# Carried-state products issued as a pair over three state buffers, and another order of work at the end of the scan

## The edit

State is kept in three buffers instead of two, so that an update waits for the product before the last one that read the state. TensorE issues both `carried` products of a tile one behind the other, after the next tile's transposes and the turn of the last gated tile. ScalarE squares the gated tile before its copies. At the last tile GpSimd takes `norm(4)` ahead of `rms_scale(2)`, and the normalised rows of the second feed-forward are transposed and split, and its first hidden product is formed, before the last `output`. The packed head is in both kernels; the diff has all that changes.

```diff
--- before.py
+++ after.py
@@ -126,7 +126,7 @@
 
         decayT, endT, hopT = sb("decayT", [P, 4 * P]), sb("endT", [P, CPS, HEADS]), sb("hopT", [P, HOPS, HEADS])
         bT, cb, xs, xd = sb("bT", [P, 2, DS]), sb("cb", [P, 2, P]), sb("xs", [P, 2, DI]), sb("xd", [P, 2, DI])
-        state, state_new = sb("state", [P, 2, DI]), sb("state_new", [P, DI])
+        state, state_new = sb("state", [P, 3, DI]), sb("state_new", [P, DI])
         y_scan, y_skip, yg, yg_sq = [sb(n, [P, DI]) for n in ("y_scan", "y_skip", "yg", "yg_sq")]
         ygT = sb("ygT", [P, XB, P])
         ss, rms = sb("ss", [P, 2]), sb("rms", [P, 2, 2])
@@ -316,11 +316,12 @@
             nc.gpsimd.tensor_tensor(hopT[:, :, :], endT[:, 0:HOPS, :], endT[:, 1:CPS, :], ALU.mult).then_inc(s_hopT, 1)
             skip(0)
             for n in range(TILES):
+                if n == TILES - 1:
+                    norm(4)
                 if n >= 1:
                     rms_scale(n - 1)
                 if n < TILES - 1:
                     skip(n + 1)
-            norm(4)
             rms_scale(TILES - 1)
             norm(5)
             ffn_scale(2)
@@ -510,14 +511,15 @@
                 silu(i, 1)
             nc.scalar.preload_act_table_set("gelu_and_others")
             for n in range(TILES):
+                if n >= 1:
+                    squared(n - 1)
                 if n < TILES - 1:
                     copies(n + 1)
                 if n >= 1:
                     turned(n - 1)
-                    squared(n - 1)
+            high(4)
             squared(TILES - 1)
             turned(TILES - 1)
-            high(4)
             gelu(2, 0)
             top(2, 0)
             gelu(2, 1)
@@ -810,11 +812,11 @@
                     grown = ps_grown[0]
                 else:
                     dve.wait_ge(s_state, c)
-                    nc.vector.tensor_tensor(state_new[:, :], ps_grown[c % 2], state[:, c % 2, :], ALU.add).then_inc(s_add, 1)
+                    nc.vector.tensor_tensor(state_new[:, :], ps_grown[c % 2], state[:, c % 3, :], ALU.add).then_inc(s_add, 1)
                     dve.wait_ge(s_add, c)
-                    since(dve, s_carried, c - 1)
+                    since(dve, s_carried, c - 2)
                     grown = state_new[:, :]
-                nc.vector.tensor_tensor(heads(state[:, (c + 1) % 2, :]), heads(grown), wide(hopT[:, c, :]), ALU.mult).then_inc(s_state, 1)
+                nc.vector.tensor_tensor(heads(state[:, (c + 1) % 3, :]), heads(grown), wide(hopT[:, c, :]), ALU.mult).then_inc(s_state, 1)
 
             def scanned(n):
                 dve.wait_ge(s_carried, 2 * n + 1)
@@ -858,8 +860,8 @@
                     normed(4)
                 scanned(n)
                 gate(n)
+            rest(4)
             residual(TILES - 2)
-            rest(4)
             residual(TILES - 1)
             stats(5)
             hidden(2, 0)
@@ -1146,7 +1148,7 @@
                 n, rows = c // 2, slice((c % 2) * Q, (c % 2 + 1) * Q)
                 if c > 0:
                     pe.wait_ge(s_state, c)
-                    nc.tensor.matmul(ps_out[n % 2][rows, :], xc[:, CCB, c * Q:(c + 1) * Q], state[:, c % 2, :], start=False, stop=True,
+                    nc.tensor.matmul(ps_out[n % 2][rows, :], xc[:, CCB, c * Q:(c + 1) * Q], state[:, c % 3, :], start=False, stop=True,
                                      skip_group_check=(n == 0)).then_inc(s_carried, 1)
 
             def within(n):
@@ -1183,11 +1185,11 @@
             pe.wait_ge(s_wout, XB)
             within(0)
             for n in range(TILES):
-                carried(2 * n)
                 if n < TILES - 1:
                     prepare(n + 1)
                 if n >= 1:
                     turn(n - 1)
+                carried(2 * n)
                 carried(2 * n + 1)
                 if n == 0:
                     pe.wait_ge(s_flag, 1)
@@ -1198,10 +1200,10 @@
                     output(n - 1)
             pe.wait_ge(s_state, HOPS)
             warm(WARM6, ps_s)
+            turn_rows(4)
             turn(TILES - 1)
-            turn_rows(4)
+            hidden(2, 0)
             output(TILES - 1)
-            hidden(2, 0)
             hidden(2, 1)
             hidden(2, 2)
             project(2, 0)
```

## The computation

```python
def block(x):                                  # x: 512 tokens x 256, one sequence per core
    x = x + 0.5 * ffn(layernorm(x), w_fc, w_proj)
    x = x + mamba(layernorm(x))                # below
    x = x + 0.5 * ffn(layernorm(x), w_fc, w_proj)
    return x

def ffn(x, w_fc, w_proj):                      # weights ternarized; 256 -> 1024 -> 256
    h = gelu(layernorm(x) @ ternary(w_fc).T)
    return layernorm(h) @ ternary(w_proj).T

def mamba(u):                                  # d_inner 512, d_state 128, 64 heads of 8
    z, xBC, dt = split(u @ in_proj_w.T)
    x, B, C = split(silu(causal_conv4(xBC) + conv_b))
    dt = softplus(dt + dt_bias);  A = -exp(A_log)
    # state_t = exp(dt*A) * state_(t-1) + dt * x_t B_t ;  y_t = C_t . state_t
    y = chunked_scan(x, dt, A, B, C) + x * D
    yg = y * silu(z)
    return (yg * rsqrt(mean(yg*yg) + 1e-5) * norm_weight) @ out_proj_w.T
```

## The kernel as it stood

| what | before |
|---|---|
| median of 3 runs (lowest to highest) | 129.39 us (128.41 to 129.46) |
| time of the profiled execution | 129.13 us |
| its span, slowest core (all cores) | 127.3 us (124.1 to 127.3) |
| busy share of the span: TensorE, VectorE, ScalarE, GpSimd | 83%, 68%, 50%, 19% |
| granted TensorE clock, mean of each core | 0.935 to 0.988 |
| from 63.5 to 87.5 us (most of the scan), TensorE and VectorE busy | 22.5 and 19.3 of 24.0 us |
| from 101.0 to 119.0 us (second feed-forward), TensorE busy | 17.5 of 18.0 us |

### Its profile

The page is one execution under the profiler, slowest core; times in us unless marked ns, Lnnn a source line. Parts: engine busy times, 40 slices in busy tenths (PEclk is TensorE's granted clock), DMA queues, the critical chain, the costliest instruction groups (busy, mean ns, idle before and its releaser), DMA issues. The chain is left out here.

```text
span 127.3 us, 1725 instructions; the slowest of 8 cores (124.1 to 127.3 us)
## 1 busy us (share of the span) xinstructions
PE 106.1 (83%) x577; PEld 68.8 (54%) x577; DVE 87.1 (68%) x215; ACT 63.9 (50%) x122; POOL 23.8 (19%) x42
## 2 busy tenths in 40 slices
PE   5365988899987979999999989989919989999700
PEld 2022656688864848844433335425518769888400
DVE  0077399957878799999929899699192365459750
ACT  4017849974392765899595041140314098566000
POOL 2022000000433260041334006023402020004030
PEclk9999999999999999999999999999985599999996
DMA  2999991000000000000000000000000000000211
GB/s 48 232 288 331 321 310 81 0 5 0 3 3 0 5 0 0 0 0 0 0 0 0 0 0 5 3 0 0 0 0 0 0 0 5 0 0 0 90 52 43
DMA packets 1453, 5.81 MB, mean 46 GB/s; under 512 B 160, under 2 KB 800, under 8 KB 928
## 3 DMA queue, kind: packets, MB, share of 16 engines
q1 hardware_dynamic: 1296, 5.59, 14.1%
q10 hardware_dynamic: 144, 0.07, 0.2%
HBM read 5.13 MB, written 0.52 MB: 44 GB/s over the span
## 5 line engine op out<-in xcount | busy, mean ns | idle before, releaser
L357 ACT ACTIVATE g<-ps_a,fc_s 128x512 f32<-128x512 f32 x14 | 9.5, 681 | 13.8 <-PE ps_a L961 13.8
L603 DVE SCALAR_TENSOR_TENSOR g_parts<-g,fc_s,g_parts 128x512 f16<-128x512 f32 x16 | 11.7, 748 | 4.2 <-ACT g_parts L362 4.2
L1003 PE MATMUL ps_q<-ones_f 128*128 128x512 f16 x26 | 10.6, 556 | 4.1 <-DMA ident_sb<-in_ident 2.8
L959 PE MATMUL ps_a<-xhi,w_fc_tern 128*128 128x256 f16 x56 | 13.3, 278 | 0.3 <-DVE w_fc_tern L676 0.3
L961 PE MATMUL ps_a<-xlo,w_fc_tern 128*128 128x256 f16 x56 | 13.2, 277 | 0.0
L362 ACT ACTIVATE g_parts<-g,fc_s 128x512 f16<-128x512 f32 x16 | 11.5, 721 | 0.5
L274 POOL TENSOR_TENSOR g_rstd<-g_eps,neg_half 128x2 f32<-128x2 f32 x4 | 3.2, 805 | 40.2 <-DVE g_eps L627 40.2
L1173 PE MATMUL ps_c<-tail_sb,ygT 128*128 128x256 f32 x32 | 9.8, 457 | 0.0
L574 DVE BATCH_NORM_STATS2 xstat<-x 128x6 f32<-128x256 f32 x12 | 4.5, 418 | 6.5 <-DMA x<-in_u 6.4
L1173 PEld LDWEIGHTS ps_c<-tail_sb,ygT 128*128 128x128 f32 x32 | 6.8, 225 | 3.6 <-issue 1.5
L991 PE MATMUL ps_p<-w_proj_tern,g_parts 128*128 128x257 f16 x64 | 8.4, 274 | 0.0
(11 more groups left out here) (182 smaller groups left out, 231.7 us busy)
## 6 DMA issues: line engine op xcount, KB each, us to landing
w_in_raw<-in_w_in SPq DMA_DIRECT2D x1, 1344.0 KB, 16.5
tail_sb<-in_tail SPq DMA_DIRECT2D x1, 1042.0 KB, 17.7
w_fc_raw<-in_w_fc SPq DMA_DIRECT2D x1, 1024.0 KB, 9.6
w_proj_raw<-in_w_proj SPq DMA_DIRECT2D x1, 1024.0 KB, 12.6
x<-in_u SPq DMA_DIRECT2D x1, 512.0 KB, 5.6
out<-x SPq DMA_DIRECT2D x4, 128.0 KB, 2.3
ident_sb<-in_ident ACTq DMA_DIRECT2D x1, 64.0 KB, 6.5
```

What stands on the lines that cost most here:

```text
L357: nc.scalar.activation(g[:, i % 3, :], hidden_bank(r, j), ACT.Gelu, scale=fc_scale).then_inc(s_gelu, 1)
L603: nc.vector.scalar_tensor_tensor(pair_view(glo, r, j), halves(g[:, i % 3, :]), g_scale, pair_view(ghi, r, j), ALU.mult, ALU.subtract).then ...
L959: nc.tensor.matmul(bank[:, b * HALF:(b + 1) * HALF], w_fc_tern[:, k, cols], xhi[STAGE[u]][:, k, tok], start=(k == 0), stop=False)
L1003: nc.tensor.matmul(bank, ones_f16[:, :], ones_f16[:, :].unsqueeze(1).to_broadcast([P, 4, P]), start=True, stop=True)
```

## Timing with the edit

Change in run time: -4.2%.

The changed kernel takes 123.06 us (median of 4 runs, 122.64 to 123.31) against 128.90 us (128.16 to 129.46). The ratio is 0.958, with a 95% interval of 0.954 to 0.963: 5.8 us less.

What follows compares the result with a forecast made beforehand. VectorE and TensorE nearly fill the scan, then one chain leads into a TensorE-bound second feed-forward. Gains of 1.4, 2.0, 0.9 and 0.4 us sum to 4.7; with little clock gain and a similar holdback: 124.8 us, range 122.7 to 127.0.

Steps and rivals of the forecast that it cites:

- Carried products that run together: Scan, tiles 1 to 3: the pair saves about 1.0 us of TensorE each; VectorE then limits, so 1.4 us counted, not 3.
- The third buffer takes away the state's wait: Scan: a third state buffer removes the state's wait; no size of its own given beside the 1.4 us.
- Moving the normalisation's power ahead in GpSimd's queue takes 2.0 us off: End of scan: normalisation waits 2.70 us for a 0.70 us power queued behind the RMS scale; moved ahead, 2.0 us go.
- Transposes into the wait (0.9 us): Before the last gate: the four transposes of the normalised rows move into TensorE's 2.77 us wait, about 0.9 us off.
- the first hidden product ahead of the output product (0.4 us): Second feed-forward's start: this order fills the hand-over to ScalarE, about 0.4 us off.
- The half clock behind the last gate: Slowest core, 5.9 us at granted clock 0.50: up to 2.9 us more if the shorter wait avoids it; little counted.
- the 4.7 us of the sum: Total expected from the scan, the normalisation's power, the transposes and the first hidden product; little clock gain counted.
- The account that it all was clock: Forecast for the kernel before with fillers, not the main prediction: 123 to 124 us if clock were the whole gain.
- The prediction's way to a slower kernel: Scan: pair waits for second state, tiles hand over later, 4.7 us lost, half clock adds 2.9: about 132 us; slower 0.02.

## Afterwards

### Why the prediction was right in time and in part wrong in its reasons

The time forecast was 124.8 us with a range of 122.7 to 127.0; 123.06 us were measured. Two sizes in it were wrong and partly offset each other, so that the time came this near is in part luck: the order of work was counted 0.7 us too high, and the clock, worth about 2 us, was hardly counted. The main cause of the gain is that the second feed-forward starts sooner: its first projection starts 33.62 us behind the first product of the scan instead of 37.58 us at full clock. That is 4.0 us from order: 1.4 from the scan and 1.9 from the wait of the normalisation up to the last turn, 0.7 behind it. About 2 us more come on the slowest core from a stretch at half clock that is gone.

- **Carried products that run together: right.** In tiles 2 and 3 both took 1.08 us where one had taken 1.07 us (in tile 1, where the second state came late, 1.30 us), and the wait of VectorE for the next tile's transposes (1.04 us) went. The prediction counted 1.4 us up to the last gate; with the old order of the scan and two buffers put back the last turn came 1.38 us later and the kernel took 124.37 us. The Trainium skill ("TensorE: Matmul & The Clock Gate", "The mechanism" of its Part 3) says that products placed on different parts of the array overlap; this trace agrees, with the 1.08 us for two products of 64 columns each.
- **The third buffer takes away the state's wait: right.** With the pair kept and two state buffers the kernel took 123.98 us, with 0.95 us of wait in one tile.
- **Moving the normalisation's power ahead in GpSimd's queue takes 2.0 us off: size right, but the gain does not hang on this move.** VectorE's wait for the power fell by 1.9 us (2.70 to 0.81). But with only this move undone the kernel took 123.20 us, the same. The power stood behind an RMS scale that was itself late, because ScalarE squared the gated tile only after a copy that waits for TensorE's turn of that tile. Rows of the kernel before, slowest core (the power started at 91.40 us):

```profile
89.26 0.17 DVE L582 TENSOR_SCALAR xvar<-xmv 128x2 f32<-128x2 f32 x1
89.32 0.60 ACT L505 ACTIVATE ygT<-ps_q 128x512 f32<-128x512 f32 x1 [4.45 <-PE ps_q L1165]
89.81 0.62 ACT L500 ACTIVATE yg_sq<-yg 128x512 f32<-128x512 f32 x1
...
90.61 0.19 POOL L283 TENSOR_SCALAR rms<-ss 128x1 f32<-128x1 f32 x1 [3.39 <-ACT yg_sq L500]
```

The change relieves this wait in three places: the turn now comes ahead of both carried products, the square ahead of the copies, the power ahead of the scale. With the square and the power put back and the pair's order kept, only 0.73 us of wait returned, so the reordered scan by itself takes off the other 1.2 us. With the old scan and the square and the power as changed, the wait was 0.81 us, so those two take off all 1.9 us without it. That the power's move alone would have done it in the kernel before was not run; the rows speak for it, since the variance was ready 2.0 us before the power started. The prediction read the last link of the queue and not why the link before it was late.

- **Transposes into the wait (0.9 us) and the first hidden product ahead of the output product (0.4 us): 1.3 us counted, 0.7 us measured** (6.69 us from the last turn, the transposes of the last gated tile, to the first projection before, 5.99 us after; that old order put back alone cost 0.68 us at full clock). The 0.9 us is near what the transposes take where the clock has dropped (0.89 us on the slowest core of the kernel with the old order behind the last gate); at full clock they took 0.60 us. The hand-over cost TensorE a wait of 0.31 us ahead of the output product, not 0.4 us. And the sum left out VectorE's queue. ScalarE's part of the first hidden product ends at 95.59 us, but VectorE starts its own at 97.57 us. It stands behind a residual that had waited 2.57 us for the output product and behind the statistics of the last rows, and TensorE waits 0.85 us for it, against 0.51 us before. That another order of VectorE's queue would get this back is read from the trace, not tried.
- **The half clock behind the last gate: seen, but sized too small.** The prediction put its price at up to 2.9 us on the slowest core and counted little of it, since other cores seemed not much faster. That step failed: six of eight cores had fallen, so nearly every core that could be the slowest paid. With nothing but filler products in the wait, the kernel before took 126.65 us against 128.73 us, all eight cores at full clock. Order (4.0 us) and clock (about 2 us) add up to the 5.8 us measured within 0.2; the 4.7 us of the sum lay 0.7 above what order gave.

The account that it all was clock is ruled out by the kernel before with the fillers: 3.6 us remained between it and the changed kernel. The prediction's way to a slower kernel, the pair delaying each tile, did not show: in tiles 2 and 3 TensorE had to wait for neither state, and in tile 1 the pair lasted 0.2 us longer.

### What to carry to other kernels

When a wait ends in a queue, follow it back a second and a third step before the gain is put down to one move: here three moves relieved one wait, and one of them could be undone for nothing. Read the granted clock behind every wait of TensorE on all cores, since the metric is the slowest core and a wait on the chain can cost much of its own length again (2.6 us behind a wait of 2.77 us on the slowest core here, 1.3 us behind one of 2.02 us); where several cores fall, that price belongs in the sum. Products on different halves of the array are worth bringing together, but check the buffer that the second of them keeps occupied.

### What the runs showed of the hardware that was not expected

**The longest wait does not settle whether the clock falls.** With 2.77 us of wait ahead of the last turn, six of eight cores fell; with 2.02 us three; with 0.39 us none. The same wait stood on every core of a kernel, so it does not decide alone. With 1.55 us none fell in the changed kernel, nor in two others with that wait, but all eight did where a further wait of 0.55 us stood shortly before it, with only four transposes between. So what TensorE did before the last wait counts too; from the longest wait alone the changed kernel and that run could not be told apart.

**VectorE and GpSimd slow each other.** The state update on VectorE took 1.29 us in the kernel before where a skip product on GpSimd had started 0.32 us ahead of it, and 0.69 us in the changed kernel, where the skip started 0.07 us after it and itself took 1.55 us. Timeline of the kernel before:

```profile
78.12 1.07 POOL L290 TENSOR_TENSOR xd<-xd,tail_sb 128x512 f32<-128x512 f32 x1
78.44 1.29 DVE L817 TENSOR_TENSOR state<-state_new,hopT 128x512 f32<-128x512 f32 x1
```

Whichever starts first keeps its time: the skip took 1.07 us when it was first, and the update 0.69 us. The Trainium skill ("SBUF — State Buffer", SBUF: two separate sides) describes a port pair that the two engines share under an exclusive lock, where the later one blocks; the two cases roughly agree, since the later one ended 0.54 us and 0.93 us after the first, a little less than the 0.69 us and 1.08 us that each takes alone. Squaring earlier lets the RMS scale and with it the skip start earlier, so VectorE got back 0.6 us in each of tiles 2 and 3; it then waited 0.58 us for the output product in each. None of this reached the end: the variance of the normalisation started 23.65 us behind the first product of the scan in the changed kernel, and 23.64 us where the square and the power were put back and the update again took 1.3 us.
